# Graph attention on eight cores: stacks of q and k filled from blocks made in place in SBUF, by one SBUF-to-SBUF DMA per head, instead of through DRAM scratch and picking matmuls

## The chip, the cores and the metric

One Trainium2 chip, eight cores. Each core computes one of the eight graphs of the batch and nothing is exchanged between cores. The metric is the device time in microseconds (us) of the slowest core. Engines are called TensorE (PE), VectorE (DVE), ScalarE (ACT), GpSimd (POOL) and SyncE (SP, which issues all DMAs here).

## The reference

Two layers on x (8, 1024, 128) with an adjacency matrix adj (8, 1024, 1024) of about 1.5% ones and a full diagonal. Each layer's output is added to x and the sum is normalised.

```python
# layer 0: 8 heads of width 16
q, k, v = x @ Wq, x @ Wk, x @ Wv                      # split into heads
scores = einsum('bhqd,bhkd->bhqk', q, k) / 4
scores = where(adj[:, None] > 0, scores, -1e9)
x = layernorm(x + softmax(scores) @ v @ Wo + bo)
# layer 1: one additive head
h = x @ W.T
e = leaky_relu((h @ a1)[:, :, None] + (h @ a2)[:, None, :], 0.2)
x = layernorm(x + softmax(where(adj > 0, e, -9e15)) @ h)
```

## The kernel before

**Scores in bf16 parts.** A core keeps queries on the free axis and keys on the partitions: a score tile is one key tile of 128 by 512 or 256 queries. To get f32 accuracy from bf16 matmuls, q and k are split into three bf16 parts each (the value rounded, the rest rounded, the rest of that), and six products of parts are summed in one matmul: a head's stack has six blocks of 16 rows, 96 rows, and a 97th row of q holds a shift (minus the query's bound, plus a lift), against a row of ones in k. `KPART` and `QPART` say which part each block holds; the stacks are the tiles `kst` and `qst` (97 rows x 8 heads x 1024).

**Units.** 64 units fill the 1024 columns of a PSUM slot each. `CHUNKS` cuts the 1024 queries into 512, 256 and 256. In chunk 0 (units 0 to 31) a unit is a key tile and two heads, in chunks 1 and 2 (16 units each) a key tile and four heads. For each unit TensorE makes the scores (line 605), ScalarE takes their exp into one of `BUFFERS` = 11 tiles `weights` (line 820), and the mask is put on either by VectorE afterwards (line 1012, `weights` times `raw > 0`) or by TensorE before the exp (line 610, a second matmul with the tile `nonedge`, made from `raw` on ScalarE at line 807). The string `MASKED_BY` has one letter per unit, `s` for VectorE (51 units), `m` for TensorE (13). A context (line 630) is then eight or sixteen f32 matmuls of `weights` with the values `vst` into the PSUM tile `acc`, `CONTEXT_LAG` units behind.

**Order.** Nothing is scheduled at run time. Each engine runs its program in order, and waits on semaphores. The tables `PE_AT`, `ACT_AT` and `DVE_AT` place every other job after a unit of that engine: `ctx`, `div`, `y`, `stats`, `norm`, `x1T`, `h`, `fi` carry a finished chunk of queries through the rest of layer 0 into layer 1, `att` are its weights, `ceiling` its masks from the adjacency tiles `raw`. PSUM has three slots, used in turn by units and jobs (`Plan`: `uses`, `slot`, `holder`), and `acc`.

**The head,** all that comes before unit 0. TensorE warms up on `ones`, then `project` (line 519) makes k and q, half of the 1024 columns at a time. Per half, ScalarE copies the first part (line 775), VectorE takes it off (`take_first`, line 996), ScalarE copies the second part (line 782), VectorE makes the third (`third_part`, line 1003). GpSimd squares the first part (line 939), and TensorE sums the squares per head (`cc`, line 551) for the shift (`negshift`, line 787). The stacks are filled in two ways. The first half of q for heads 0 to 3 goes through TensorE: 16 matmuls with a picking matrix (`stack_heads`, line 536) put the blocks on the right rows in PSUM, and `lift_heads` on ScalarE and VectorE copies them to `qst` (lines 768, 989). All else goes through DRAM: SyncE sends each part to a scratch tensor (`send_part`, line 433), waits until it has landed, and loads it into the stacks in three runs of blocks per group of four heads (`load_stack`, line 445); the shift goes the same way (lines 437, 451). Between these SyncE loads the eight `raw` tiles of 512 KB. The values, `fold` (weights of layer 1) and `vsum` use `acc`; `xsum`, `spread` and `widest` on VectorE (`DVE_AT[-1]`) run ahead of the first mask.

A second program computes everything exactly in f32 if the bounds on the scores are exceeded; it doesn't run with these inputs.

Of the kernel before, what the change touches and what calls it, by code (L numbers as in the profile page):

```python
# [39 lines left out]
KPART = (0, 1, 2, 0, 1, 0)  # L40
QPART = (2, 1, 0, 1, 0, 0)
BLOCKS = len(KPART)

K_RUNS = ((0, 0, 3), (3, 0, 2), (5, 0, 1))
Q_RUNS = ((0, 0, 3), (3, 1, 2), (5, 2, 1))
# [8 lines left out]
MASKED_BY = ("sssmsssmsmssmsss" "ssssssssmssssmms" "ssmsssssssssmsss" "ssssmmssssssssmm")  # L54
# [27 lines left out]
CONTEXT_LAG = [[6, 6], [6, 6], [7, 6]]  # L82
# [17 lines left out]
class Plan:  # L100


    def __init__(self, tiles, heads, unit_cols):
# [3 lines left out]
        for c, (lo, hi) in enumerate(CHUNKS):  # L107
# [6 lines left out]
            if c == 0:  # L114

                turns.sort(key=lambda turn: (turn[0] // 2, turn[1] // HEADS))
# [34 lines left out]
def build_fast(nc, sems, needed, needed_made, out_done, x, xT, adjT, Wq, Wk, Wv, Wo, bo, W, a, out):  # L151
# [31 lines left out]
    with ExitStack() as ctx:  # L183
# [1721 lines left out]
```

## Time and profile before

| | |
|---|---|
| three runs, us | 134.38, 136.7, 133.66 (median 134.38) |
| profiled execution, us | 133.92 |
| its span on the slowest core (7), us | 132.2 |
| spans of the eight cores, us | 127.2 to 132.2 |
| PE, DVE, ACT, POOL busy, us | 113.7, 106.0, 86.5, 20.5 |
| first exp (core 7), us from the span's start | 22.09 |
| DMA packets, MB | 9343, 10.54 |

The profile is of one execution. Its rows give instructions as line of the kernel, engine, operation, tiles written and read, and shapes. Times are us from the span's start unless marked ns. "Idle before" is how long the engine stood idle ahead of the instruction, with what ended it. Instructions of one engine can overlap by some hundredths of a microsecond, so durations add up to a little more than the time they take. L12 is line 12.

### The profile page before, as it was taken

What the parts mean: (1) busy time and instruction counts of PE and PEld (TensorE: products, weight loads), DVE (VectorE), ACT (ScalarE), POOL (GpSimd) and SP (SyncE); (2) the same over time, 40 slices, a digit from 0 to 9 for tenths busy, and PEclk for the clock granted to TensorE, in tenths of its full rate; (3) what the DMA queues carried; (4) which work ended last, traced back from release to release, by engine and by line L of the source; (5) the groups of instructions that cost most, each with busy time, mean ns of one, the idle gap of its engine ahead of it and who ended that gap; (6) DMA issues with size and microseconds to landing.
All of it is one profiled execution on the core that took longest, in us unless ns stands there. A gap on an engine that the chain in (4) does not pass through costs nothing.

```text
span 132.2 us, 2438 instructions; the slowest of 8 cores (127.2 to 132.2 us)
## 1 busy us (share of the span) xinstructions
PE 113.7 (86%) x894; PEld 62.5 (47%) x894; DVE 106.0 (80%) x184; ACT 86.5 (65%) x125; POOL 20.5 (15%) x34
## 2 busy tenths in 40 slices
PE   6897975899999999999967998989999799989500
PEld 6642453522222222253725744754664399889500
DVE  4028494899897999997899979999979976797930
ACT  4227558989999999999984699597974311300070
POOL 6908600010000000000000050000040002440230
PEclk9999999999999999999999999999999999999965
DMA  2643567954589439700000000000000000000014
GB/s 37 185 175 95 184 188 179 265 214 92 129 240 397 152 85 160 201 2 0 5 0 0 0 5 0 0 0 5 0 0 7 0 0 0 7 0 0 5 45 129
DMA packets 9343, 10.54 MB, mean 80 GB/s; under 512 B 1177, under 2 KB 8038, under 8 KB 9326
## 3 DMA queue, kind: packets, MB, share of 16 engines
q1 hardware_dynamic: 9326, 10.32, 28.0%
q8 instruction: 9, 0.15, 0.6%
q14 instruction: 8, 0.07, 0.2%
HBM read 8.40 MB, written 1.92 MB: 78 GB/s over the span
## 4 chain that ended last, share of the span: by engine, by line
PE 40%; DVE 19%; ACT 12%; issue 10%; DMA 7%; POOL 5%; SPq 2%; ACTq 1%; POOLq 0%; DVEq 0%
PE acc L630 11%; DVE weights L1012 10%; PE slot L605 9%; ACT weights L820 8%; PE slot L685 5%; DMA qst<-q_scratch 4%; DMA xT_sb<-in_xT 3%; PE slot L519 3%; PE slot L610 3%; PE slot L536 2%; DVE atts L1003 2%; PE slot L670 2%; DVE stats L1042 2%; SPq L445 2%; POOL rstd L944 1%
## 5 line engine op out<-in xcount | busy, mean ns | idle before, releaser
L820 ACT ACTIVATE weights<-slot 128x1024 f32<-128x1024 f32 x64 | 62.3, 1034 | 7.9 <-PE slot L605 4.9
L1012 DVE SCALAR_TENSOR_TENSOR weights<-raw,weights 128x1024 f32<-128x1024 int32 x51 | 59.7, 1217 | 2.5 <-ACT weights L820 2.4
L605 PE MATMUL slot<-qst,kst 97*128 97x256 bf16 (+1 forms) x192 | 38.6, 309 | 3.6 <-DMA kst<-k_scratch 2.4
L630 PE MATMUL acc<-weights,vst 128*17 128x256 f32 (+1 forms) x384 | 34.0, 454 | 0.5 <-DVE weights L1012 0.4
L605 PEld LDWEIGHTS slot<-qst,kst 97*128 97x128 bf16 x192 | 16.8, 98 | 28.3 <-ACT weights L820 12.4
L944 POOL TENSOR_TENSOR rstd<-vareps,minus_half 128x2 f32<-128x2 f32 (+1 forms) x3 | 4.2, 1413 | 77.7 <-DVE vareps L1049 77.7
L685 PE MATMUL slot<-hst,atts 128*128 128x129 f32 x128 | 15.5, 276 | 0.0
L685 PEld LDWEIGHTS slot<-hst,atts 128*128 128x128 f32 x128 | 14.9, 192 | 0.3 <-issue 0.2
L630 PEld LDWEIGHTS acc<-weights,vst 128*17 128x17 f32 x384 | 7.9, 96 | 13.9 <-issue 5.8
L1087 DVE SCALAR_TENSOR_TENSOR atts<-query_exp,key_floor,ceiling 128x256 f32<-128x256 f32 (+2 forms) x20 | 12.0, 654 | 0.0
L610 PE MATMUL slot<-nonedge,minus 128*128 128x256 bf16 (+1 forms) x38 | 10.9, 313 | 0.1
L899 ACT ACTIVATE ctxn<-x,offset,rstd 128x128 f32<-128x128 f32 x6 | 2.4, 480 | 12.1 <-POOL offset L971 12.1
L996 DVE TENSOR_TENSOR atts<-slot,atts 128x512 f32<-128x512 f32 x4 | 2.7, 684 | 6.7 <-ACT atts L775 6.7
L1054 DVE TENSOR_SCALAR ceiling<-raw 128x1024 bf16<-128x1024 int32 x8 | 5.4, 685 | 0.7 <-DMA raw<-in_adjT 0.7
L807 ACT ACTIVATE nonedge<-raw,cutoff 128x1024 bf16<-128x1024 int32 x4 | 4.7, 1165 | 1.4 <-DMA raw<-in_adjT 1.4
L939 POOL TENSOR_TENSOR atts<-atts 128x512 bf16<-128x512 bf16 x4 | 4.9, 1260 | 3.8 <-ACT atts L775 3.8
L775 ACT ACTIVATE atts<-slot 128x512 bf16<-128x512 f32 x4 | 2.3, 591 | 4.8 <-PE slot L519 4.8
L706 PE MATMUL acc<-ones 128*128 128x128 f32 x18 | 4.2, 430 | 1.1 <-POOL ones L913 1.1
L610 PEld LDWEIGHTS slot<-nonedge,minus 128*128 128x128 bf16 x38 | 3.7, 98 | 2.3 <-ACT nonedge L807 0.6
L536 PE MATMUL slot<-atts,pick_q 128*97 128x512 bf16 x16 | 3.8, 382 | 1.0 <-DVE atts L1003 1.0
L854 ACT ACTIVATE xT_sb<-slot 128x256 f32<-128x256 f32 (+1 forms) x3 | 1.4, 455 | 4.7 <-PE slot L663 4.7
L706 PEld LDWEIGHTS acc<-ones 128*128 128x128 f32 x18 | 3.9, 330 | 1.1 <-POOL ones L913 1.1
(126 smaller groups left out, 103.0 us busy)
## 6 DMA issues: line engine op xcount, KB each, us to landing
raw<-in_adjT SPq DMA_DIRECT2D x8, 512.0 KB, 6.6
k_scratch<-atts SPq DMA_DIRECT2D x6, 128.0 KB
kst<-k_scratch SPq DMA_DIRECT2D x4, 192.0 KB, 3.4
qst<-q_scratch SPq DMA_DIRECT2D x3, 192.0 KB, 4.1
xT_sb<-in_xT SPq DMA_DIRECT2D x2, 256.0 KB, 4.4
kst<-k_scratch SPq DMA_DIRECT2D x4, 128.0 KB, 3.5
x_sb<-in_x SPq DMA_DIRECT2D x1, 512.0 KB, 11.0
qst<-q_scratch SPq DMA_DIRECT2D x3, 128.0 KB, 4.2
```

The lines of the kernel that those rows point to most:

```text
L536: mm = pe.matmul(ps[0:SROWS, n * HALF:(n + 1) * HALF], pick_q[:, 2 * i + n, at], (squares[0] if at == 3 else parts[0][:, at])[:, 0:HALF], ...
L605: mm = pe.matmul(ps[:, i * w:(i + 1) * w], kst[:, h0 + i, t * 128:(t + 1) * 128], qst[:, h0 + i, cols_of[c]], start=True, stop=not by_pe)
L610: mm = pe.matmul(ps[:, i * w:(i + 1) * w], minus[:], nonedge[:, MASK_TILES.index(t), cols_of[c]], start=False, stop=True)
L630: mm = pe.matmul(acc[VW * i:VW * i + HD + 1, g * HALF:g * HALF + w], vst[:, t, g * HG + i], weights[:, u % BUFFERS, at:at + w], start=(t = ...
L685: mm = pe.matmul(out_place[k], atts[:, j, k * 128:(k + 1) * 128], hst[:, j], start=lead not in banks_begun, stop=(j == T - 1 and k == last))
L706: pe.matmul(acc[:, 0:128], ones[:], ones[:], **kw)
L820: act.activation(weights[:, u % BUFFERS], place(("unit", u))[:], ACT.Exp, scale=SCALE).then_inc(exp_done, 1)
L939: pool.tensor_tensor(squares[s][:, cols], p0, p0, ALU.mult).then_inc(squares_made[s], 1)
L944: pool.tensor_tensor(rstd[:, tt], vareps[:, tt], minus_half[:, tt], ALU.pow).then_inc(rstd_made, 1)
L1012: dve.scalar_tensor_tensor(out=to, in0=raw[:, t, cols_of[c]].unsqueeze(1).to_broadcast([128, per, w]), scalar=0.0, in1=to, op0=ALU.is_gt, ...
L1054: dve.tensor_scalar(ceiling[:, t], raw[:, t], 0, CEILING, ALU.is_gt, ALU.mult).then_inc(ceiling_made[t], 1)
L1087: dve.scalar_tensor_tensor(out=atts[:, j, lo:hi], in0=query_exp[:, lo:hi], scalar=key_floor[:, j:j + 1], in1=ceiling[:, j, lo:hi], op0=ALU ...
```

## The change

- The six blocks of a head now lie in one tile, `parts[s]` (128 rows x 6 blocks x 1024), in the order `KPART` = (0, 0, 0, 1, 1, 2), `QPART` = (0, 1, 2, 0, 1, 0). ScalarE and VectorE write each part into its first block, and VectorE copies it to its others (`copy_part`). Both tiles share memory with `atts` and the last `weights` buffer, hence two more waits.
- SyncE loads a head's stack with one DMA per half of the columns, from `parts` to `kst` or `qst`, 16 rows x 6 blocks to 96 rows (`load_pair`, two heads): 32 DMAs of 96 KB. The shift goes from `negshift` to row 97 of `qst` in one DMA per half. `send_part`, `send_shift`, `load_stack` and the DRAM tensors go, as do `stack_heads`, `lift_heads` and the picking matrices.
- The squares move from GpSimd to VectorE.
- q and k of a half of the columns share a PSUM slot; the values, `fold` and `vsum` each get a slot of the rota; the sums of squares go to `acc`. `clear` writes all of `acc` once: it takes the place of most of the warm-up and of two zeroing matmuls, and `FILLERS` = 3 more are issued after the values.
- Chunk 0 takes key tiles 0 to 3 with heads 0 to 3, then with heads 4 to 7, then key tiles 4 to 7 (`FIRST_TILES` = 4); before it went through all heads after every two key tiles.
- `BUFFERS` is 12; `MASKED_BY` has 52 `s` and 12 `m`; the tables of jobs and `CONTEXT_LAG` are changed. `widest`, `xsum`, `spread` on VectorE and `mask1` and half of the shift on ScalarE move behind the first units.
- The order of SyncE's transfers is new; `raw[1]` is now ahead of all stack loads.

The diff, cut to its core:

```diff
-KPART = (0, 1, 2, 0, 1, 0)
-QPART = (2, 1, 0, 1, 0, 0)
+KPART = (0, 0, 0, 1, 1, 2)
+QPART = (0, 1, 2, 0, 1, 0)
-MASKED_BY = ("sssmsssmsmssmsss" "ssssssssmssssmms" "ssmsssssssssmsss" "ssssmmssssssssmm")
+MASKED_BY = ("sssmsssssmsmssms" "ssssmsmsssssssms" "sssmssssssssssss" "ssssmmssssssssmm")
...
 PE_AT = {
+    1: [("cc", 0)], 6: [("fold", 0)], 10: [("vsum", 0)], 40: [("ctx", 0)], 42: [("ctxT", 0)], 43: [("wo", 0)],
...
 ACT_AT = {
+    1: [("shift", 0), ("mask1", 0)], 6: [("folded", 0)], 7: [("mask2", 0)], 13: [("mask6", 0)], 28: [("mask7", 0)],
...
 DVE_AT = {
+    1: [("widest", 0)], 2: [("xsum", 0)], 3: [("spread", 0)], 7: [("usq", 0), ("ceiling2", 0)],
+    8: [("lengths", 0)], 11: [("ceiling0", 0), ("ceiling3", 0), ("ceiling6", 0)], 14: [("ceiling5", 0)],
+    21: [("ceiling1", 0)], 22: [("too_far", 0)], 25: [("ceiling7", 0)], 28: [("bias", 0)],
+    38: [("div", 0), ("ceiling4", 0)], 41: [("y", 0), ("stats", 0)], 43: [("norm", 0)], 45: [("needed", 0)],
+    47: [("h", 0)], 49: [("att0", 0)], 50: [("att1", 0)], 52: [("div", 1)], 57: [("y", 1), ("stats", 1)],
...
+FIRST_TILES = 4
+FILLERS = 3
-CONTEXT_LAG = [[6, 6], [6, 6], [7, 6]]
+CONTEXT_LAG = [[4, 7], [7, 6], [6, 6]]
...
-                turns.sort(key=lambda turn: (turn[0] // 2, turn[1] // HEADS))
+                turns.sort(key=lambda turn: (turn[0] // FIRST_TILES, turn[1] // HEADS, turn[0] // 2, turn[1]))
...
-    BUFFERS = 11
+    BUFFERS = 12
...
+        parts = [atts[:, 3 * s:3 * s + 3].rearrange("p t n -> p (t n)").bitcast(BF16).rearrange("p (b n) -> p b n", b=BLOCKS)
                  for s in range(2)]
...
+            def load_pair(s, i, c):
+
+                stack = (qst, kst)[s]
+                sp.wait_ge(blocks_made[s], c + 1)
+                for h in (2 * i, 2 * i + 1):
+                    sp.dma_start(stack[0:KROWS, h, halves[c]], parts[s][h * HD:(h + 1) * HD, :, halves[c]]).then_inc(stack_in[s, i, c], 16)
...
             load_raw(0)
...
             load_raw(1)
+            load_pair(1, 0, 0)
+            load_pair(0, 0, 0)
             load_shift(0)
+            load_pair(1, 1, 0)
+            load_pair(0, 1, 0)
+            load_pair(1, 2, 0)
+            load_pair(1, 3, 0)
             load_raw(2)
+            load_pair(0, 2, 0)
             load_raw(3)
+            load_pair(0, 3, 0)
+            load_raw(4)
+            load_pair(1, 0, 1)
+            load_pair(1, 1, 1)
+            load_raw(5)
+            load_pair(1, 2, 1)
+            load_pair(1, 3, 1)
+            load_raw(6)
             load_shift(1)
+            for i in range(H // 2):
+                load_pair(0, i, 1)
+            load_raw(7)
+            load_x()
...
+            def clear(c):
+
+                pe.matmul(acc[:, halves[c]].rearrange("p (i n) -> p i n", n=128), ones[:], ones[:].unsqueeze(1).to_broadcast([128, HALF // 128, 128]), **kw)
...
-            for _ in range(9):
+            clear(0)
+            clear(1)
+            for _ in range(2):
                 pe.matmul(acc[:, 0:128], ones[:], ones[:], **kw)
...
-            for i in range(HG // 2):
-                stack_heads(i)
-            all_square_sums()
+            square_sums(0, 0)
             values()
+            for _ in range(FILLERS):
+                clear(1)
...
             first_part(0, 1)
-            lift_heads(0)
+            make_shift(0)
+            copy_values()
             second_part(1, 1)
             second_part(0, 1)
-            make_shift()
...
+            def copy_part(s, c, part):
+
+                blocks = [b for b, i in enumerate((QPART, KPART)[s]) if i == part]
+                if part == 1:
+                    dve.wait_ge(part1_made[s], c + 1)
+                to = slice(blocks[1], blocks[-1] + 1, blocks[-1] - blocks[-2] if len(blocks) > 2 else 1)
+                return dve.tensor_copy(parts[s][:, to, halves[c]],
+                                       parts[s][:, blocks[0]:blocks[0] + 1, halves[c]].to_broadcast([128, len(blocks) - 1, HALF]))
...
             take_first(1, 0)
+            copy_part(1, 0, 0)
             take_first(0, 0)
+            square(0, 0)
             third_part(1, 0)
+            copy_part(0, 0, 0)
             third_part(0, 0)
             take_first(1, 1)
             take_first(0, 1)
-            lift_heads(1)
+            square(0, 1)
+            square(1, 0)
+            square(1, 1)
+            copy_part(1, 1, 0)
+            third_part(1, 1)
+            copy_part(0, 1, 0)
+            third_part(0, 1)
```

`third_part` now ends with `copy_part(s, c, 1)`, whose increment of `blocks_made` is what `load_pair` waits for.

## Rows read from the trace of the kernel before

**Rows 1.** the list of cores: span and mean granted TensorE clock

```profile
core 5: 127.2 us, clock 0.986
...
core 7: 132.2 us, clock 0.979
```

**Rows 2.** the page, costliest groups: busy us, mean ns, idle before and its releaser

```profile
L1012 DVE SCALAR_TENSOR_TENSOR weights<-raw,weights 128x1024 f32<-128x1024 int32 x51 | 59.7, 1217 | 2.5 <-ACT weights L820 2.4
```

**Rows 3.** timeline of core 7, unit phase: start us, us, engine, operation, count [idle]

```profile
35.69 9.75 ACT L820 ACTIVATE weights<-slot 128x1024 f32<-128x1024 f32 x10 [0.26 <-PE slot L610]
...
64.32 4.62 DVE L1012 SCALAR_TENSOR_TENSOR weights<-raw,weights 128x1024 f32<-128x1024 int32 x4
68.86 0.35 DVE L1026 RECIPROCAL rden<-slot 128x32 f32<-128x32 f32 x1
```

**Rows 4.** core 7, who waited for whom: us in total, times, longest

```profile
DVE weights L1012 <- ACT weights L820: 2.4, 2, 1.8
DVE x L1064 <- POOL rstd L944: 2.3, 3, 0.9
...
DVE x_sb L1060 <- DMA bo_all<-in_bo: 1.2, 1, 1.2
...
DVE ceiling L1054 <- DMA raw<-in_adjT: 0.7, 1, 0.7
```

**Rows 5.** timeline of core 7, the head

```profile
5.86 2.04 PE L519 MATMUL slot<-xT_sb,wk 128*128 128x512 f32 x2 [0.60 <-DMA xT_sb<-in_xT]
...
10.28 0.69 DVE L996 TENSOR_TENSOR atts<-slot,atts 128x512 f32<-128x512 f32 x1 [1.01 <-ACT atts L775]
10.40 4.93 POOL L939 TENSOR_TENSOR atts<-atts 128x512 bf16<-128x512 bf16 x4 [3.76 <-ACT atts L775]
...
10.87 1.02 PE L519 MATMUL slot<-xT_sb,wq 128*128 128x512 f32 x2
...
10.89 2.55 DVE L1003 TENSOR_TENSOR atts<-atts 128x512 bf16<-128x512 f32 x2
...
18.56 1.35 SPq L445 DMA_DIRECT2D kst<-k_scratch  x3
...
21.46 1.02 PE L605 MATMUL slot<-qst,kst 97*128 97x512 bf16 x4 [2.44 <-DMA kst<-k_scratch]
...
22.09 1.94 ACT L820 ACTIVATE weights<-slot 128x1024 f32<-128x1024 f32 x2 [0.37 <-PE slot L605]
...
23.21 1.22 DVE L1012 SCALAR_TENSOR_TENSOR weights<-raw,weights 128x1024 f32<-128x1024 int32 x1 [1.79 <-ACT weights L820]
```

**Rows 6.** timeline of core 5, VectorE, the same operation as 68.86 on core 7

```profile
63.77 0.35 DVE L1026 RECIPROCAL rden<-slot 128x32 f32<-128x32 f32 x1
```

**Rows 7.** groups of VectorE by form on core 7

```profile
L1054 DVE TENSOR_SCALAR ceiling<-raw 128x1024 bf16<-128x1024 int32 x8 | 5.4, 685 | 0.7 <-DMA raw<-in_adjT 0.7
...
L1122 DVE TENSOR_REDUCE xsum<-xT_sb 128x1 f32<-128x1024 f32 x1 | 1.2, 1209 | 0.0
...
L1115 DVE COPY awide<-acol 128x128 f32<-128x128 f32 x1 | 0.2, 218 | 0.0
```

**Rows 8.** DMA issues of core 7: count, KB each, median us to landing

```profile
raw<-in_adjT SPq DMA_DIRECT2D x8, 512.0 KB, 6.6
...
qst<-q_scratch SPq DMA_DIRECT2D x3, 128.0 KB, 4.2
...
out<-ctxn SPq DMA_DIRECT2D x1, 128.0 KB, 2.1
```

**Rows 9.** core 7 by stretch: last three columns are clock, DMA share, GB/s

```profile
32.80:33.80 1.00, 1.00 (x8) 0.33 (x10) 1.00 (x1) 1.00 (x2) 0.00 (x0) 1.00 0.68 101
...
40.50:42.50 2.00, 2.00 (x20) 0.44 (x12) 1.29 (x2) 1.99 (x4) 0.00 (x0) 1.00 1.00 410
...
50.20:51.20 1.00, 1.00 (x10) 0.15 (x10) 1.00 (x2) 1.00 (x2) 0.00 (x0) 1.00 0.97 191
```

More of the change, by code:

```diff
@@ L136, in __init__ @@
         self.contexts_to = {key: i + 1 for i, key in enumerate(contexts)}
-        uses = [("job", use) for use in (("k", 0), ("q", 0), ("heads", 0), ("heads", 1), ("cc", 0))]
-        uses += [(kind, what) for kind, what in self.steps
-                 if kind == "unit" or kind == "job" and what[0] not in ("fold", "vsum")]
+        uses = [("job", use) for use in (("qk", 0), ("qk", 1), ("v", 0))]
+        uses += [(kind, what) for kind, what in self.steps if kind == "unit" or kind == "job" and what[0] != "cc"]
         uses += [("job", ("tail", i)) for i in range(3)]
@@ L299, in build_fast @@
         acc_read = sem("acc_read")
-        picks_made = sem("picks_made")
-        heads_made = [sem(f"heads{i}_made") for i in range(HG // 2)]
         wqk_in = [sem("wq_in"), sem("wk_in")]
@@ L363, in free_for @@
             name, c = what
-            if name in ("q", "k"):
-                return [(rest_made["qk".index(name)], 2)]
-            return [(heads_made[c], 1)] if name == "heads" else [(taken[name], c + 1)]
+            if name == "qk":
+                return [(rest_made[0], c + 1), (rest_made[1], c + 1)]
+            return [(setup_copied, 1)] if name == "fold" else [(taken[name], c + 1)]
         att_jobs = []
@@ L435, in send_shift @@
-            def send_shift():
-                sp.wait_ge(negshift_made, 1)
-                sp.dma_start(shift_scratch, negshift[:]).then_inc(shift_out, 16)
-            def load_stack(s, g, c):
-                heads = slice(g * HG, (g + 1) * HG)
-                stack, runs = (qst, Q_RUNS) if s == 0 else (kst, K_RUNS)
-                sp.wait_ge(parts_out[s][c], 48)
-                for r, i, n in runs:
-                    sp.dma_start(stack[r * HD:(r + n) * HD, heads, halves[c]],
-                                 scratch[s][heads, i:i + n, :, halves[c]].rearrange("h i d n -> (i d) h n")).then_inc(stack_in[s, g, c], 16)
@@ L566, in fold_second_layer @@
-                pe.matmul(acc[:, 386:387], dencol[:].rearrange("p h w -> p (h w)"), ones[:, 0:1], **kw).then_inc(setup_mm, 1)
+                ps = place(("job", ("fold", 0)))
+                pe.transpose(ps[:, 0:D], w_of[:], ident[:])
+                pe.matmul(ps[:, D:D + 2], w_of[:], acol[:], **kw)
+                pe.matmul(ps[:, 256:256 + D], w_of[:], awide[:], **kw).then_inc(full["fold"], 1)
             def values():
@@ L782, in second_part, with make_shift @@
-                act.activation(parts[s][:, 1, cols], rest[s][:, cols], ACT.Copy).then_inc(parts_made[s], 1)
-            def make_shift():
-                act.wait_ge(full["cc"], 4)
-                act.activation(negshift[:], place(("job", ("cc", 0)))[0:H], ACT.Identity, bias=lift[:],
+                at = KPART.index(1) if s == 1 else QPART.index(1)
+                act.activation(parts[s][:, at, halves[c]], rest[s][:, halves[c]], ACT.Copy).then_inc(part1_made[s], 1)
+            def make_shift(c):
+                act.wait_ge(full["cc"], c + 1)
+                act.activation(negshift[:, halves[c]], acc[0:H, halves[c]], ACT.Identity, bias=lift[:],
```

252 lines of the change are left out of this document (81 added, 171 removed), and 10 rows, old and new, of tables (ACT_AT, DVE_AT).

## The prediction

> **What bounds the kernel now.** I read the list of cores first: the span is that of the slowest core, 7, and core 5 ends 5.0 us before it with the same program [rows 1]. The page's costliest groups then name the engines that work through the same 64 units: beside ScalarE's exps and TensorE's scores and contexts, VectorE's mask, 51 x 1.217 [rows 2]. Instructions overlap a little, so I price by pitch, from the timeline: 10 exps in 9.75 us (0.97 each), and 4 masks from 64.32 to the next instruction at 68.86 (1.14 each) [rows 3]. A unit thus costs 0.97 us on ScalarE; a masked one 1.14 on VectorE, plus all of VectorE's side work. VectorE should be the tightest, and the waits confirm it: from its first mask (23.21) to its first `div` (68.86, 45.65 us later) it waits only 0.6 for an exp (the 2.4 less the 1.8 ahead of the first mask), 0.7 for `raw` and 1.2 for `bo_all`, 2.5 us in all [rows 3 to 5].
>
> Before 22.09 there is no exp at all: that is the head the change rebuilds. In it TensorE waits 2.4 us for `kst` out of DRAM before the first scores at 21.46 [rows 5]. Two cores of one execution show what an earlier head is worth: on core 5 `div` begins at 63.77, on core 7 at 68.86, 5.1 us apart, and their spans differ by 5.0 [rows 1, 3, 6]. So what is won at `div` 0 arrives at the end in full. I do the sum on VectorE of core 7, up to `div` 0.
>
> **The head, VectorE.** Until `take_first` of q at 10.28 nothing changes that matters; the new copy of k's block stands in a gap of about one microsecond. The warm-up has 1280 columns where it had 1152, a tenth more; the first projection's 0.60 us wait for `xT` covers that [rows 5]. Then come, per half, squares, two copies of a part, and the third part. A `take_first` or a lone `third_part` lasts 0.69, with some 0.63 from start to start [rows 5]. The two `third_part`s now at 10.89 take 2.55 together beside POOL's squares (the POOL row at 10.40); alone they would take 1.3, so taking the squares from POOL returns 1.2 us [rows 5].
>
> The in-place copies and bf16 squares are not in the trace. From above: as slow as the reduction over 1024 elements, 1.21; from below: the COPY of 128 elements, 0.22. The nearest row, one source, 1024 elements, bf16 out, is `ceiling`, 0.685, 0.6 in sequence; for 512 elements I go between it and the small COPY, 0.42, 0.36 in sequence [rows 7]. A square I price as a `third_part`, 0.63. Then: 10.28 + take 0.63 + square 0.63 + third k 0.63 + copy 0.42 = k's first half ready at 12.6; + copy 0.6 + third 0.63 + copy 0.42 = q ready at 14.2. Then two takes (1.26), three squares (1.9), and twice copy, third, copy (3.2): VectorE is free for the first mask at 20.5, against 23.21. ScalarE keeps up: it has two part copies per half and operand, as before.
>
> The Trainium skill ("VectorE: DVE Perf Modes", section "The perf-mode tier table (the rule you actually need)") has dense bf16 SBUF copies at four times and bf16 `tensor_tensor` at twice the base rate. No row here shows either. By it VectorE would be free at about 18.3.
>
> **The head, transfers and TensorE.** SyncE issues three transfers in 1.35 us, 0.45 each [rows 5]. The second q transfer of heads 0 and 1 goes out at 14.65. Landing of an SBUF-to-SBUF transfer has no row; the bounds are 2.1 (`out`, 128 KB) and 4.2 (a `qst` load behind others) [rows 8], so 16.8 to 18.9. A projection, 512 f32 columns, takes at most the 1.02 at 10.87 [rows 5]; `values`, 1024 columns, is two of those, from 12.3 (the squares' sums) to 14.3, and the three fillers are three more, to at most 17.4: that is inside the landing's bounds, so the fillers cost 0.6 at the low bound and nothing else. First exp 0.63 after the first scores (21.46 to 22.09): 18.0 to 19.5. Its end, 19.0 to 20.5, is not after 20.5, so the landing is covered by VectorE's backlog. The picking matmuls, both `lift_heads` and ScalarE's picks come off the head and are inside these times.
>
> **What moves into the unit phase.** `widest` (1.21 like `xsum`, and two links: 1.6), `xsum` (1.2 [rows 7], 1.1 in sequence), `spread` (0.3) ran before the first mask and now run between masks; one `third_part` (0.6) leaves: +2.4 us. Both orders have 31 masks up to unit 38 and the same seven ceilings. Gone: the `bo_all` wait (the x load is issued some 15 us earlier, as the writes to DRAM fall away, and is wanted at the same time), the wait for an exp, and the raw wait if rows land as below. VectorE's `div` 0 then begins at 20.5 + (45.65 - 2.5) + 2.4 = 66.05, against 68.86: 2.8 us earlier. ScalarE reaches the end of exp 38 at 18.3 + 39 x 0.97 + `shift` 0.55 + four masks 4.2 + `folded` 0.7 + `acc` 1.2 = 62.8; it isn't the bound even if it loses 1.3 to `fold`, which TensorE holds at step 6 until `spread` is done (20.5 + three masks 3.4 + 1.6 + 1.1 + 0.2 = 26.8, ScalarE there at 26.4). Queued behind `fold` on TensorE are the scores of unit 7 and on; three slots of scores and VectorE's own queue cover it.
>
> After `div` 0: one more mask than before (52 for 51), +1.14; two masks instead of one stand between `stats` and `norm`, which covers the 0.9 us wait for POOL's `rstd` [rows 4]: -0.9. The twelfth weights buffer and the removed masking matmul relieve ScalarE and TensorE, not VectorE: nothing. From unit 48 on the orders agree. Sum: -2.8 + 1.1 - 0.9 = -2.6.
>
> **The transfers as a load.** 32 head transfers of 96 KB, all from 16 partitions. With the queue full (share 0.97), the present q loads move 191 GB/s, 0.5 us for the 98 thousand bytes of a head. The bounds: 0.45, the issue; and 0.97, from the second in which the tail of k loads, mostly runs into 16 partitions, moves 101 GB/s [rows 9]. I take 0.5, since it is the row with full engines. Raw tiles move at 410 GB/s, 1.3 us each. `raw[6]` stands behind 24 heads and four tiles: with about a microsecond before the data move and one after, it lands at 13.8 + 24 x 0.5 + 5 x 1.3 + 1 = 33.3. Its reader on VectorE, `ceiling6` at unit 11, comes at 20.5 + nine masks 10.2 + the jobs between 5.4 = 36.1; ScalarE's `mask6` at about 36. `raw[3]` (issue 21.1 + 6.6 median = 27.7 [rows 8]) is wanted by mask 5 at 28.1 (four masks and 3.0 of jobs after 20.5). Both are in time, the second barely.
>
> **Rivals.**
> 1. *Cheap copies.* VectorE is free when exp 0 ends, 19.3. Then `raw[3]` is late by 0.8, since mask 5 asks at 26.9: `div` 0 at 19.3 + 45.55 + 0.8 = 65.65, 0.4 ahead of the forecast: 130.9. For it: bf16 halves the bytes. Against: no such row. The tier table of the Trainium skill's "VectorE: DVE Perf Modes" speaks for this one.
> 2. *Dear copies.* At 1.21 for 1024 elements and 0.69 for 512 the head grows by 4 x 0.6 + 4 x 0.27 = 3.5: free at 24.0, `div` 0 at 69.6: 134.8. A `fold` or `raw` wait that VectorE does feel would end at the same place.
> 3. *Slower: reads from 16 partitions.* At 0.97 a head `raw[6]` lands at 44.6, 8.5 us after `ceiling6` asks, and VectorE is the bound: 131.3 + 8.5 = 139.8. It begins to cost above 0.6 a head, and takes back the whole gain at about 0.73. For it: the 101 GB/s row. Against: two neighbouring heads lie on different partitions, and in the row the engines are only 0.68 busy.
> The Trainium skill ("SBUF — State Buffer", section "Door 1: The DMA port swizzle (why `[64,N]` ≈ `[32,N]`)") bears on rival 3: 16 partitions reach four of sixteen ports, measured there at 104 GB/s, and two transfers hardly overlap. By it a head takes about 0.94 and the kernel, by this sum, about 139; no row here reads from 16 partitions, so whether the trace agrees is open.
>
> **The numbers.** The profiled execution took 133.92 us: 132.2 of span and 1.7 around it. 133.92 - 2.6 = 131.3. The median of the three runs, 134.38, stands 0.46 above that execution; I forecast 131.5. Chances: forecast with row prices 0.37 (its own range 129.5 to 133), cheap copies 0.23, dear copies or new waits 0.21, slow reads 0.19. A measurement of this kernel can tell about 2% from no change. Faster by over 2% (under 131.7): most of the first two cases, 0.47. Within 2%: the rest of them, rival 2, and rival 3 below 0.86 a head: 0.37. Slower: 0.16. The range runs from 129.2, below cheap copies with no raw wait, into rival 3 at 137.0.
>
> **What would show it.** First exp at 17.5 to 19.5 on the slowest core. First mask at 19 to 20.5 (24: rival 2). A bf16 copy of 1024 elements at 0.69; 0.4 is rival 1, 1.2 rival 2. VectorE's wait for `raw` under 1 us in all; 5 or more is rival 3, to be seen at `ceiling6`. `div` 0 at 65.5 to 66.5. If `div` 0 comes there and the end does not follow, the step from `div` to the end is wrong.

## The result, and the profile after

The changed kernel takes 138.15 us (median of 4 runs, 137.04 to 139.09); the kernel before, run beside it, 134.06 (4 runs, 133.66 to 136.7). The ratio is 1.029, with a 95% interval of 1.017 to 1.041: slower, though a slowdown of under 2% isn't ruled out; 131.5 us was forecast and 137.0 was the upper end.

In some executions, whatever the kernel, the cores of one die had a lower clock than the others (down to 0.81, and then some 8 us more) or the whole run took over 1.5% longer than the kernel's fastest, so a median below that holds such runs is marked *, the undisturbed runs stand beside it, and the ratios are of undisturbed runs alone.

First the list of cores (span, mean granted TensorE clock), against [rows 1]:

```profile
core 2: 130.2 us, clock 0.977
core 3: 135.6 us, clock 0.935
...
core 7: 133.9 us, clock 0.948
```

The profiled execution took 137.58 us. Core 3 is the slowest, core 7 is 1.7 us longer than before, core 2 is shorter than core 7 was before. The clock fell with the time: before, core 7 had 0.979.

**The head** came out better than forecast. Timeline of core 7, against [rows 5]:

```profile
8.75 0.42 DVE L942 COPY atts<-atts 128x1024 bf16<-128x1024 bf16 x1
9.08 0.68 DVE L933 TENSOR_TENSOR atts<-slot,atts 128x512 f32<-128x512 f32 x1
9.68 0.42 DVE L928 TENSOR_TENSOR atts<-atts 128x512 bf16<-128x512 bf16 x1
...
11.75 0.29 DVE L942 COPY atts<-atts 128x512 bf16<-128x512 bf16 x1
...
18.01 1.22 DVE L959 SCALAR_TENSOR_TENSOR weights<-raw,weights 128x1024 f32<-128x1024 int32 x1 [1.49 <-ACT weights L770]
```

```profile
16.24 1.02 PE L566 MATMUL slot<-qst,kst 97*128 97x512 bf16 x4 [1.15 <-DMA qst<-negshift]
```

```profile
16.87 1.94 ACT L770 ACTIVATE weights<-slot 128x1024 f32<-128x1024 f32 x2 [2.25 <-PE slot L566]
```

First exp at 16.87, 5.2 us earlier than at 22.09; first mask at 18.01, not 23.21. Before that mask VectorE is idle for 1.49 us: its copies are done, it waits for the exp.

**Then 5.2 us are lost again, and 1.6 more.** `div` 0 begins at 70.44 (before 68.86). From the first mask to it are 52.43 us, before 45.65. The timeline of VectorE on core 7, against [rows 3]:

```profile
55.23 4.62 DVE L959 SCALAR_TENSOR_TENSOR weights<-raw,weights 128x1024 f32<-128x1024 int32 x4
62.53 1.23 DVE L959 SCALAR_TENSOR_TENSOR weights<-raw,weights 128x1024 f32<-128x1024 int32 x1 [2.67 <-ACT weights L770]
64.93 2.36 DVE L959 SCALAR_TENSOR_TENSOR weights<-raw,weights 128x1024 f32<-128x1024 int32 x2 [1.18 <-ACT weights L770]
68.05 1.23 DVE L959 SCALAR_TENSOR_TENSOR weights<-raw,weights 128x1024 f32<-128x1024 int32 x1 [0.75 <-ACT weights L770]
70.44 0.36 DVE L973 RECIPROCAL rden<-slot 128x32 f32<-128x32 f32 x1 [1.17 <-PE slot L611]
```

Four waits, 5.77 us; in its last 14 us before `div` 0 the kernel before had none for an exp, only 1.2 us for `bo_all`. ScalarE on the same core shows the first cause, and the stretches of 2 us (busy time of PE, PEld, DVE, ACT, POOL, then clock, DMA share, GB/s) show the second:

```profile
51.51 4.69 ACT L770 ACTIVATE weights<-slot 128x1024 f32<-128x1024 f32 x5
61.40 1.94 ACT L770 ACTIVATE weights<-slot 128x1024 f32<-128x1024 f32 x2 [5.21 <-remote]
```

```profile
56.00:58.00 2.00, 2.00 (x20) 1.03 (x18) 2.00 (x3) 0.20 (x1) 0.00 (x0) 1.00 0.02 0
58.00:60.00 2.00, 0.28 (x4) 0.00 (x0) 1.86 (x2) 0.00 (x0) 0.00 (x0) 1.00 0.00 0
60.00:62.00 2.00, 0.00 (x0) 0.00 (x0) 0.00 (x0) 0.60 (x1) 0.00 (x0) 0.96 0.00 0
62.00:64.00 2.00, 1.52 (x7) 0.88 (x8) 1.23 (x1) 2.00 (x4) 0.00 (x0) 0.50 0.00 0
64.00:66.00 2.00, 2.00 (x11) 0.15 (x8) 1.07 (x1) 1.75 (x2) 0.00 (x0) 0.50 0.00 0
66.00:68.00 2.00, 2.00 (x12) 1.04 (x8) 1.29 (x2) 1.66 (x3) 0.00 (x0) 0.50 0.00 0
68.00:70.00 2.00, 2.00 (x23) 1.13 (x23) 1.23 (x1) 1.77 (x2) 0.00 (x0) 0.83 0.04 8
```

ScalarE stops for 5.21 us before exp 34, although TensorE had gone through the scores of that unit by 56 us and its buffer had been free since before 53. The profile calls the releaser "remote": the awaited semaphore was not counted up when its instruction ended. The trace's semaphore events give the delay: the last matmul of unit 33 ended at 54.44 and was counted at 54.46, that of unit 34 ended at 55.97 and was counted only at 61.38, and exp 34 began 0.02 us later. Then TensorE, which had stood idle, gets 0.50 of its clock (1.2 GHz) from 62 to 69 us, and the next masks wait for exps that wait for slow scores.

Around such a delay the trace records no semaphore event at all, of any engine, for some microseconds. I call this stretch the silence. Here is the longest one between 50 and 76 us, worked out from those events, as length@start in us for cores 0 to 7 (where nothing is held up, the longest is 0.8 us):

```
before       0.7@71 1.4@71 0.6@72 2.3@71 0.8@70 1.1@69 2.8@67 0.8@73
after        2.5@59 4.6@58 3.5@59 4.2@59 2.9@57 4.7@56 3.1@57 4.3@57
flags_late   6.5@67 7.6@67 3.6@68 4.9@69 5.0@66 6.5@66 4.3@65 5.3@66
early_write  5.2@59 7.9@57 1.9@62 0.6@62 4.8@58 3.9@62 5.0@60 6.7@59
both128      1.1@61 0.9@51 4.1@57 5.7@57 4.9@58 5.3@58 4.9@60 4.8@59
flags_32     0.8@56 0.6@53 0.8@62 0.6@66 0.8@56 0.8@65 0.7@52 0.8@63
flags_eight  0.8@56 0.8@66 0.8@57 0.8@57 0.8@61 0.8@58 0.8@56 0.8@56
flags_none   0.8@56 0.8@54 0.8@56 0.8@54 0.8@57 0.8@55 0.8@56 0.8@55
```

The length is that of a gap in the record, not of the hold-up itself. Some events are missing from it: on core 7 of the changed kernel three masks end at 57.59, 58.72 and 59.86, and none of them is ever recorded (50 events of VectorE's semaphore, 53 in `flags_eight` and `flags_none`). So it is shown that TensorE's events came up to 5.4 us late on this core, but not that no semaphore moved at all.

(The names from the third on are the experiments below.) In both kernels the silence, where it is over 1 us, follows 9 to 14 us behind the issue of one small transfer: the test whether the exact program must run writes 128 flags, 4 bytes from each partition, to DRAM and reads them back as a row. The rows of SyncE on cores 7 and 3:

```profile
46.78 0.33 SPq L469 DMA_DIRECT2D flag_scratch<-too_far  x1
53.56 0.26 SPq L471 DMA_DIRECT2D too_far_row<-flag_scratch  x1
```

```profile
49.81 0.33 SPq L469 DMA_DIRECT2D flag_scratch<-too_far  x1
62.87 0.26 SPq L471 DMA_DIRECT2D too_far_row<-flag_scratch  x1
```

The second row of each is issued when the write has been confirmed: after 6.8 and 13.1 us. On core 7 the 144 packets of the write had all started by 47.84, 1.1 us after the issue, so it is the confirmation that takes long. On core 3 the silence (58.9 to 63.1 us) began before the reading back was issued, so the reading back doesn't start it. The change moved this test in VectorE's order from unit 28 to unit 22 (`too_far` in the diff); the prediction counted it as one of the jobs that stay the same.

**A smaller loss is the adjacency tiles.** Core 3 of the changed kernel, waits of VectorE in the timeline:

```profile
26.72 3.50 DVE L959 SCALAR_TENSOR_TENSOR weights<-raw,weights 128x1024 f32<-128x1024 int32 x3 [2.04 <-DMA raw<-in_adjT]
...
38.31 0.69 DVE L1001 TENSOR_SCALAR ceiling<-raw 128x1024 bf16<-128x1024 int32 x1 [2.52 <-DMA raw<-in_adjT]
```

4.56 us on core 3; on core 7 the same two cost 0.95 and 0.55 us. The kernel before made the ceiling of tile 6 after unit 17, the changed kernel makes it after unit 11.

### The profile page after: what moved, and what is told of

It is laid out like the page before. It is cut to its first block, busy times and chain, and to the rows that moved or that the text cites. A ratio compares the mean times of both kernels' runs of the same rounds, so it can differ in the third digit from the quotient of the medians.

```text
span 135.6 us, 2389 instructions; the slowest of 8 cores (130.2 to 135.6 us)
## 1 busy us (share of the span) xinstructions
PE 116.4 (86%) x868; PEld 59.9 (44%) x868; DVE 107.1 (79%) x192; ACT 84.1 (62%) x118; POOL 15.8 (12%) x30
## 4 chain that ended last, share of the span: by engine, by line
PE 36%; DVE 17%; issue 13%; ACT 12%; SPq 7%; DMA 5%; POOL 4%; another core or an unknown queue 3%; ACTq 1%; POOLq 0%; DVEq 0%
PE acc L592 10%; ACT weights L770 8%; DVE weights L959 8%; PE slot L566 8%; SPq L422 6%; PE slot L647 5%; DMA raw<-in_adjT 5%; PE acc L508 3%; DVE stats L989 2%; PE slot L632 2%; PE slot L571 2%; PE slot L635 1%; ACT ctxn L848 1%; PE slot L611 1%
## 5 line engine op out<-in xcount | busy, mean ns | idle before, releaser
L959 DVE SCALAR_TENSOR_TENSOR weights<-raw,weights 128x1024 f32<-128x1024 int32 x52 | 61.1, 1218 | 6.9 <-ACT weights L770 4.8
L566 PE MATMUL slot<-qst,kst 97*128 97x256 bf16 (+1 forms) x192 | 40.5, 326 | 6.1 <-ACT weights L770 3.1
L592 PE MATMUL acc<-weights,vst 128*17 128x256 f32 (+1 forms) x384 | 36.5, 478 | 1.6 <-DVE weights L959 1.5
L566 PEld LDWEIGHTS slot<-qst,kst 97*128 97x128 bf16 x192 | 17.5, 102 | 31.7 <-ACT weights L770 12.1
L592 PEld LDWEIGHTS acc<-weights,vst 128*17 128x17 f32 x384 | 7.8, 97 | 16.6 <-issue 7.3
L508 PE MATMUL acc<-ones 128*128 128x512 f32 x10 | 6.5, 796 | 1.1 <-POOL ones L862 1.1
L933 DVE TENSOR_TENSOR weights<-slot,atts 128x512 f32<-128x512 f32 x2 | 1.4, 686 | 5.5 <-ACT atts L722 5.5
L780 ACT ACTIVATE ctxT<-acc,vbias 128x256 f32<-128x256 f32 (+1 forms) x6 | 3.2, 547 | 1.9 <-PE acc L592 1.9
L892 POOL TENSOR_TENSOR uroot<-unorm,half 128x1 f32<-128x1 f32 x1 | 0.6, 564 | 26.6 <-DVE denbias L1081 26.6
L508 PEld LDWEIGHTS acc<-ones 128*128 128x128 f32 x10 | 2.2, 244 | 3.0 <-issue 2.0
## 6 DMA issues: line engine op xcount, KB each, us to landing
out<-ctxn SPq DMA_DIRECT2D x1, 128.0 KB, 2.1
```

Of the source, the lines that this page charges most:

```text
L508: pe.matmul(acc[:, halves[c]].rearrange("p (i n) -> p i n", n=128), ones[:], ones[:].unsqueeze(1).to_broadcast([128, HALF // 128, 128]), **kw)
L566: mm = pe.matmul(ps[:, i * w:(i + 1) * w], kst[:, h0 + i, t * 128:(t + 1) * 128], qst[:, h0 + i, cols_of[c]], start=True, stop=not by_pe)
L592: mm = pe.matmul(acc[VW * i:VW * i + HD + 1, g * HALF:g * HALF + w], vst[:, t, g * HG + i], weights[:, u % BUFFERS, at:at + w], start=(t = ...
L959: dve.scalar_tensor_tensor(out=to, in0=raw[:, t, cols_of[c]].unsqueeze(1).to_broadcast([128, per, w]), scalar=0.0, in1=to, op0=ALU.is_gt, ...
```

## The experiments

Theory F: the flags' write is the cause of the silence, and the silence with the slow clock behind it is why the kernel is slower. Its rival U: the pause belongs to that place of the program (in the expectations the silence is called a hold-up of all updates). Spans and positions are of each kernel's profiled execution; medians are of all its runs.

**1. The flags' test back at unit 28** (`flags_late`).

```diff
-    21: [("ceiling1", 0)], 22: [("too_far", 0)], 25: [("ceiling7", 0)], 28: [("bias", 0)],
+    21: [("ceiling1", 0)], 25: [("ceiling7", 0)], 28: [("bias", 0), ("too_far", 0)],
```

> Changed kernel with one job moved: the flags' test (`too_far`) stands after unit 28 as it did before the change, not after unit 22. Theory F (the flags' write to DRAM, 144 packets of 4 bytes whose completions come 7 to 11 us after the issue, holds up every semaphore update of the core for 2.5 to 4.7 us; TensorE falls idle in it and then gets 0.50 of its clock): the hold-up moves with the issue, from 56 to 63 us to about 66 to 72 us; exps 34 and 35 run on time; `div` of core 7 at 65.5 to 68; 133.5 to 136.5 us. Rival U (the stall belongs to that place of the program: code loading, the ring of buffers, the place of the contexts): the pause stays before exp 34 or 35 at 56 to 63 us, 3 to 5 us long, and the time stays at 138 +- 1 us.

141.2 us*, the undisturbed run 141.4. The silence moved with the write, from 56 to 59 us to 65 to 69 us, so the place is F's. But it became longer, 3.6 to 7.6 us, and the time did not fall: that the test moved from unit 28 to 22 is not what made the kernel slower. Core 5, VectorE:

```profile
61.01 5.76 DVE L959 SCALAR_TENSOR_TENSOR weights<-raw,weights 128x1024 f32<-128x1024 int32 x5
72.61 0.36 DVE L973 RECIPROCAL rden<-slot 128x32 f32<-128x32 f32 x1 [5.84 <-remote]
```

Exps 34 and 35 ran on time here, and `div` 0 itself waited 5.84 us. On core 7, where `div` began at 62.89 and ahead of the silence, the span was 129.4. The expected 133.5 to 136.5 us was wrong: I had taken the length of the silence as fixed.

**2. Eight flags** (`flags_eight`). The same edit on the kernel before is `before_eight`.

```diff
-        flag_scratch = nc.dram_tensor("flag_scratch", [1, 128], I32, kind="Internal").ap()
+        flag_scratch = nc.dram_tensor("flag_scratch", [1, H], I32, kind="Internal").ap()
-            sp.dma_start(flag_scratch.rearrange("o h -> h o"), too_far[:]).then_inc(flags_out, 16)
+            sp.dma_start(flag_scratch.rearrange("o h -> h o"), too_far[0:H]).then_inc(flags_out, 16)
-        too_far_row = sb("too_far_row", [1, 128], I32)
+        too_far_row = sb("too_far_row", [1, H], I32)
```

> Changed kernel that writes and reads back 8 flags, not 128 (all 128 rows hold the same margin but the first 8, which also hold the heads' slack, so no information is lost). Theory F: if the number of 4-byte packets is what holds the updates up, the pause before exp 34 or 35 falls from 3 to 5 us to under 0.5 us, no granted clock of 0.50 stands at 60 to 70 us, and the time is 132 to 134.5 us. If any round trip through DRAM does it, the pause stays and so does the time (138 +- 1 us). Rival U: 138 +- 1 us.

142.68 us*, the undisturbed runs 135.33 and 135.88; the kernel before on that chip 137.57*, undisturbed 135.48 and 136.71. The silence is gone on all eight cores, and the way through DRAM is short. SyncE, then ScalarE, then two stretches of core 3:

```profile
49.66 0.31 SPq L469 DMA_DIRECT2D flag_scratch<-too_far  x1
50.95 0.21 SPq L471 DMA_DIRECT2D too_far_row<-flag_scratch  x1
```

```profile
54.37 6.53 ACT L770 ACTIVATE weights<-slot 128x1024 f32<-128x1024 f32 x7
60.69 0.77 ACT L780 ACTIVATE ctxT<-acc,vbias 128x512 f32<-128x512 f32 x1
61.26 2.03 ACT L770 ACTIVATE weights<-slot 128x1024 f32<-128x1024 f32 x2
```

```profile
62.00:64.00 2.00, 2.00 (x18) 0.83 (x16) 2.00 (x3) 2.00 (x4) 0.00 (x0) 1.00 0.00 0
64.00:66.00 2.00, 2.00 (x26) 1.36 (x26) 2.00 (x2) 2.00 (x3) 0.00 (x0) 1.00 0.04 8
```

The write is confirmed after 1.3 us instead of 6.6 to 16.6 (over all cores of the kernels with 128 flags), exps 34 and 35 follow without a gap, and the clock stays at 1.00 (2.4 GHz). `div` 0 of core 7 begins at 66.10. The time is about 1 us above the range that F gave; part of what remains is in experiment 5. Why the confirmation takes so long with 128 flags no run shows. The Trainium skill ("DMA: Bandwidth & Descriptors", section "🔬 Anatomy of one DMA — SWDGE (gpsimd) path") puts most of a transfer's fixed time on confirming that the last byte has landed, longest where the target is HBM; it tells this of a transfer issued by GpSimd, and here SyncE issues. The 6.6 to 16.6 us seen here go far beyond its 2 us; 8 flags to the same DRAM took 1.2 to 1.3 us, so the target alone doesn't make the difference, and no run here writes the flags anywhere else.

**3. No way through DRAM at all** (`flags_none`).

```diff
-            sp.dma_start(flag_scratch.rearrange("o h -> h o"), too_far[:]).then_inc(flags_out, 16)
-            sp.wait_ge(flags_out, 16)
-            sp.dma_start(too_far_row[:], flag_scratch).then_inc(flags_in, 16)
...
-                dve.wait_ge(flags_in, 16)
-                dve.tensor_reduce(needed[:], too_far_row[:], AX_X, ALU.max).then_inc(needed_made, 1)
+                dve.memset(needed[:], 0).then_inc(needed_made, 1)
```

> Changed kernel without the flags' write to DRAM and without the load back; the value that tells whether the exact part must run is set to 0 on VectorE (left out: the test's way through DRAM). Theory F: no pause before exps 34 and 35, no hold-up of all semaphore updates above 1.2 us between 30 and 100 us, TensorE's clock at 1.00 in 55 to 100 us, `div` of core 7 at 64 to 66.5, time 131.5 to 134 us: 4 to 6 us below the changed kernel. Rival U: pause and time stay, 138 +- 1 us.

139.4 us* (4 runs), the undisturbed run 132.38, one more without a core near 0.81 at 135.34; in the first the spans are 127.1 to 130.4 and `div` 0 of core 7 is at 65.09. As F had it: 5.2 us below the 137.58 us of the changed kernel's profiled execution. U falls. This kernel loads its raw tiles as `flags_eight` does, so the 3 us between 132.38 and 135.33 are not explained by the flags; one or two undisturbed runs each are too few to say more.

**4. The kernel before with eight flags** (`before_eight`).

> Kernel before with the same cut to 8 flags. Its flags leave at 58.6 us and a hold-up of 1.1 to 2.8 us of all updates stands at 67 to 71 us on five of its eight cores, near `div`. Theory F: these go, time 132.5 to 134.5 us, that is 0 to 1.5 us below the kernel before, so the flags cost the changed kernel more than they cost the kernel before. Rival U: no difference, 134 +- 0.5 us.

134.84 us* (10 runs), ratio to the kernel before 0.992, interval 0.983 to 1.001. Its own silences of up to 2.8 us at 67 to 71 us are gone, for a gain of 0.8%, not told apart from nothing. In the kernel before the write was issued at 54 to 59 us and the silence came 4 to 5 us behind `div` 0, not ahead of it. Core 6 shows the longest, with a wait of 1.83 us ahead of an exp at 70.34 where the others near it are 0.3 to 0.5:

```profile
67.48 1.02 ACT L820 ACTIVATE weights<-slot 128x1024 f32<-128x1024 f32 x1 [0.47 <-PE slot L610]
70.34 1.94 ACT L820 ACTIVATE weights<-slot 128x1024 f32<-128x1024 f32 x2 [1.83 <-PE slot L605]
```

On equal terms, eight flags in both and on one chip, the change is worth nothing yet, rather a loss: 135.33 and 135.88 against five undisturbed runs from 133.19 to 135.08.

**5. The adjacency tiles** (`raw_early8`, `ceil_late8`, `both8`), all with eight flags. The first edit is that of `raw_early8`, the second that of `ceil_late8`; `both8` has both.

```diff
             load_pair(0, 1, 0)
+            load_raw(2)
+            load_raw(3)
             load_pair(1, 2, 0)
             load_pair(1, 3, 0)
-            load_raw(2)
             load_pair(0, 2, 0)
-            load_raw(3)
```

```diff
-    7: [("mask2", 0)], 13: [("mask6", 0)]
+    7: [("mask2", 0)], 17: [("mask6", 0)]
-    11: [("ceiling0", 0), ("ceiling3", 0), ("ceiling6", 0)], 14: [("ceiling5", 0)],
+    11: [("ceiling0", 0), ("ceiling3", 0)], 14: [("ceiling5", 0)], 17: [("ceiling6", 0)],
```

> Changed kernel with 8 flags; raw tiles 2 and 3 are issued before the key stacks of heads 4 to 7 and the query stack of heads 4 and 5, not after or between them. They should land at about 22.5 and 24 us where they landed at 24.7 and 27.8 us on core 3. Theory R: the waits before the masks of tiles 2 and 3 (0.4 to 0.8 and 1.2 to 2.1 us with 8 flags) go, `div` comes 1 to 2 us earlier, 133 to 134.5 us. Rival S: the stacks of heads 4 to 7 come 1.2 us later and TensorE or ScalarE waits for them at unit 8 instead; 135 +- 1 us.

134.22 us* (4 runs), the undisturbed run 132.5. On core 1 the waits at masks 4 and 5 shrank from 2.4 us with eight flags to 0.8, but the one at `ceiling6` grew to 4.8: what is won earlier is only waited for later, on the cores where tile 6 is late. `div` 0 of that core stayed at 70.07, against 69.99. Theory R, that the raw waits are the rest of the loss, is right about the place, but this move alone gave this core nothing.

> Changed kernel with 8 flags; only the ceiling and the mask of tile 6 go to unit 17 (VectorE) and unit 17 (ScalarE), from 11 and 13. Theory R: the wait of 1.0 to 4.0 us for raw tile 6 at 36 to 40 us goes, `div` comes 1 to 2.5 us earlier, 133 to 134.5 us. Rival S: the wait comes back elsewhere (TensorE lacks the mask of tile 6 at unit 20), 135 +- 1 us.

134.33 us* (4 runs), undisturbed 133.17 and 133.45, ratio to the kernel before 0.980, interval 0.970 to 0.989. This puts the ceiling of tile 6 back where the kernel before had it. The wait at tile 6 is gone from all cores and `div` 0 comes at 64.3 to 65.8 on seven; the eighth, core 4, waited 2.6 us for a raw tile at 27.2, had 0.50 of the clock from 29.2 to 39.5 and reached `div` 0 at 69.74.

> Changed kernel with 8 flags, and both moves of the next two kernels together: raw tiles 2 and 3 are fetched ahead of the key stacks of heads 4 to 7, and the ceiling and mask of tile 6 are made after unit 17, not after units 11 and 13. Theory R (what is left of the loss after the flags are cut is VectorE waiting for raw tiles 2, 3 and 6, 3.3 to 7.8 us of idle time a core between first mask and `div`): idle time of VectorE in that stretch 1 to 2.5 us a core, `div` of the slowest core at 64 to 66 us, time 131 to 133.5 us, which is below the kernel before. Rival S (those waits are slack that another engine would fill: TensorE's clock of 0.50 at 18 to 24 us and its order of contexts bound the phase): idle time stays at 3 us or more, now behind ScalarE or TensorE, 134 to 136 us.

132.15 us* (6 runs, 129.99 to 132.86), undisturbed 129.99 and 130.92; the kernel before on that chip 136.4*, undisturbed 135.01 to 137.02. The ratio is 0.959, interval 0.949 to 0.969. This version beats both kernels. `div` 0 begins at 63.5 to 66.7. Core 1, whom VectorE waited for in `flags_eight` and in `both8` (us in total, times, longest):

```profile
DVE ceiling L1001 <- DMA raw<-in_adjT: 4.0, 1, 4.0
DVE weights L959 <- ACT weights L770: 2.6, 2, 1.4
DVE weights L959 <- DMA raw<-in_adjT: 2.4, 2, 2.1
```

```profile
DVE weights L959 <- ACT weights L770: 3.6, 5, 1.4
DVE x L1011 <- POOL rstd L885: 1.2, 2, 0.6
```

6.4 us of waiting for `raw` went and came back as 1.0 us of waiting for exps; the core's span fell from 133.4 to 128.5 us. Rival S falls: most of the waiting did not come back.

**6. Those moves with all 128 flags** (`both128`).

> The fastest version so far (raw tiles 2 and 3 fetched earlier, ceiling and mask of tile 6 after unit 17) with all 128 flags put back. Theory F (the write of 128 flags of 4 bytes costs by itself, whatever the raw tiles do): a hold-up of all updates of 2.5 us or more returns at 55 to 65 us on most cores, TensorE's clock is 0.50 after it, and the time is 134.5 to 138 us, 3 to 5 us over the version with 8 flags (132.15 us). Rival (the hold-up only hurt because the raw waits had used up the lead of the exps): 132 to 133.5 us.

137.68 us* (5 runs), undisturbed 137.41 to 137.68, ratio to the kernel before 1.013, interval 1.006 to 1.020. `both8` stood at 0.959, each against the kernel before on its own chip: the 120 flags more cost 5.4% of the time of the kernel before. Core 5, ScalarE:

```profile
53.06 4.69 ACT L770 ACTIVATE weights<-slot 128x1024 f32<-128x1024 f32 x5
63.06 1.94 ACT L770 ACTIVATE weights<-slot 128x1024 f32<-128x1024 f32 x2 [5.31 <-remote]
```

Six cores had a silence of 4.1 us or more. Core 0, which had only 1.1 us of it, ended at 127.4, like a core of `both8`. Core 1 had none (0.9 us) and still ended at 134.1: its TensorE had 0.50 of the clock from 30.2 to 40.4 us, long before the silence of the others. So not every long core is the flags' work, but the write costs by itself, whatever the raw tiles do.

**7. 32 flags** (`flags_32`).

> Changed kernel that writes 32 flags, not 128 or 8. If the length of the hold-up goes with the number of 4-byte packets: completions 2 to 3 us after the issue, hold-up 0.8 to 1.5 us, time near that with 8 flags (135 us). If there is a step (several packets to each of the 16 DMA engines), the hold-up is 2.5 us or more and the time is 137 to 139 us.

135.39 us* (2 runs), the undisturbed run 134.3. Neither side is right in full: confirmation took 3.2 to 8.3 us, as long as with 128 on some cores, but no core had a silence over 0.8 us. A late confirmation alone costs nothing that shows here, since nothing but a test at `needed` waits for it; the silence does.

**8. An early write to DRAM** (`early_write`), with 128 flags.

```diff
             load_shift(0)
+            sp.dma_start(early_scratch, negshift[:, halves[0]]).then_inc(early_out, 16)
             load_pair(1, 1, 0)
```

> Changed kernel with all its 128 flags, and one more write to DRAM of 4 KB (half of the shifts, which nobody reads) at about 14 us. The kernel before wrote its parts to DRAM early and its hold-up at 67 to 71 us was 1.1 to 2.8 us long; the changed kernel's flags are its first write to DRAM and their hold-up is 2.5 to 4.7 us. If being the first write is what makes it long, it is under 2.8 us on all cores here, and the completions come within 7 us. If the many 4-byte pieces do it by themselves, 2.5 to 5 us as in the changed kernel.

141.38 us* (3 runs), the undisturbed run 142.17. There are silences of 1.9 to 7.9 us on seven cores and none over 0.8 on core 3, whose span was 128.0. So it isn't that the flags are the first write. Why the kernel before had a shorter silence or none, and `flags_late` with the write at the same time of 54 to 60 us a longer one, stays open.

**9. One filler more** (`fill4`, on `both8`).

```diff
-FILLERS = 3
+FILLERS = 4
```

> The fastest version so far with one more filler matmul (0.46 us) on TensorE ahead of unit 0, where it stood idle for 0.4 to 1.1 us before the granted clock fell to 0.50 at 18 to 20 us on seven of eight cores (core 4 of that run had no fall, and the smallest span, 127.1 us). Theory C (that idle time is what the fall follows, and the fall costs 1 to 3 us of exps that start late): fewer cores show 0.50 at 18 to 25 us, time 130.5 to 132 us. Rival: the idle time of 1.3 to 1.9 us between units 1 and 2 (waiting for the query stack of heads 2 and 3) is enough for the fall, nothing changes, 132 +- 0.7 us.

132.39 us*, undisturbed 131.33 and 132.76, against 129.99 and 130.92 for `both8` on another chip: no gain is seen. Cores 4, 5 and 6 had no clock of 0.50 in the unit phase, `both8` had one such core; whether the filler did that is not settled by one profile each. But the cores of this one profile show how much later `div` 0 comes with the slow clock:

```
core   TensorE at 0.50 (us)   VectorE idle, first mask to div 0   div 0 at
4, 5, 6   none                1.3                                 62.6 to 63.8
1, 2, 3   3.4 us, from 19-20   1.4 to 1.7                          63.3 to 64.0
7         6.8 us, 19.1-25.9   3.0                                 64.9
0         10.2 us, 20.1-30.3  4.6                                 67.5
```

Beside the cores without it, 3.4 us at 1.2 GHz early in the unit phase go with 0.1 to 0.4 us more of idle time on VectorE, 10.2 us with 3.3. The idle time is nearly all waiting for exps; that all of it comes of the clock is inferred.

## Why the prediction was wrong, point by point

- **What bounds the kernel, and that a gain at `div` 0 reaches the end: right.** From `div` 0 to the end of the span core 7 took 133.9 - 70.4 = 63.5 us; before, 132.2 - 68.9 = 63.3. The forecast had +0.2. One of its terms can be checked by itself: the waits for POOL's `rstd` ahead of `x` fell from 2.3 to 1.2 us, forecast -0.9.
- **The price of the copies and squares: missed by size, in the good direction.** 1024 bf16 elements took 0.42 us, not 0.6 to 0.69, 512 took 0.29, not 0.42, and a square 0.42, not 0.63. That is rival 1. VectorE was free at 16.5 (18.01 less the 1.49 of waiting), where 20.5 was forecast. Some 2.8 us of this are the sizes; the other 1.2 are that `take_first` of q began at 9.08 and not at 10.28, which the prediction had as unchanged. First exp and first mask, 16.87 and 18.01, came ahead of the ranges named for them. The tier table of the Trainium skill's "VectorE: DVE Perf Modes" spoke for cheap copies; here the trace agrees in direction: the copy is 2.9 times as fast as the reduction over 1024 elements (1.21), the square 1.6 times as fast as the subtraction with an f32 source (0.69).
- **Landing of the first stacks: right in its length.** On core 7 the second q transfer was issued at 12.95, not 14.65, and had landed at 15.71 (2.8 us, inside 2.1 to 4.2). But the first scores waited last for another transfer, the shift, issued at 13.57 and landed at 15.89, for which the prediction had no term.
- **Work moved into the unit phase, +2.4 us: right.** From first mask to `div` 0, with 31 masks in both, VectorE is busy for 44.95 us after and 42.55 before.
- **"Gone: ... the wait for an exp": this is the step that failed.** The sum put this wait, and any new one, at nothing. Core 7 was idle for 7.47 us between first mask and `div` 0 (3.1 before), 5.77 of them in or behind the silence and the slow clock. With the 2.4 us of more work, these 4.4 us of more idle time took back the 5.2 us of the earlier start and 1.6 more. What the runs showed in place of the zero is the hold-up behind the write of 128 flags: I asked of every job what it costs on its engine and never what the transfer it starts does. That `too_far` moved by six units is not the reason, since `flags_late` moved it back and was no faster. Why the write hurts this kernel more than the one before, which has the same write, stays open beyond this: in the kernel before the silence was absent on four cores, at most 2.8 us long, and came behind `div` 0. Without those 5.77 us `div` 0 would be at 64.7 and the time near 132 (an estimate), which is where the undisturbed run of `flags_none` is (65.1, 132.38).
- **"The raw wait" gone: half wrong.** Tile 6 was to land at 33.3 and was waited for until 35.3 on core 7 and 38.3 on core 3. Two terms of that sum were mis-sized. The first is the issue of a head's transfer: SyncE needs 2.46 us for four, 0.62 each, not 0.45 (first row below), so the heads ahead of the raw tiles are paced by the issue and not by the 0.5 us of the sum. The second is the transfers behind them. From the issue of `raw[2]` (19.41 on core 7, 18.36 on core 3) to tile 6 stand twelve heads and five raw tiles, 13.5 us by the sum; they took 15.9 us on core 7 and 19.9 on core 3, with the DMA engines full on both (the two stretches are of core 7, then core 3). Why core 3 moved less no run shows.

```profile
16.91 2.46 SPq L422 DMA_DIRECT2D kst<-atts  x4
```

```profile
30.00:32.00 2.00, 1.89 (x16) 1.30 (x13) 2.00 (x6) 1.42 (x2) 0.00 (x0) 1.00 1.04 313
```

```profile
30.00:32.00 2.00, 2.00 (x13) 0.94 (x5) 2.00 (x4) 0.00 (x0) 0.00 (x0) 0.50 1.06 255
```

- **Rival 3, the only one that ended slower: not what happened.** 16-partition reads at 0.97 a head would have put `ceiling6` at 44.6, and it was waited for until 35.3 to 38.3. With transfers issued every 0.62 us and two neighbouring ones landing 0.6 to 0.7 us apart (13.80 and 14.50, 17.16 and 17.78 on core 7), 96 KB move at about 150 GB/s (an estimate from these times). The Trainium skill's "SBUF — State Buffer", section "Door 1: The DMA port swizzle (why `[64,N]` ≈ `[32,N]`)", has 104 GB/s for one transfer from 16 partitions; these transfers, of neighbouring heads on different partitions, were not held to it.
- **"ScalarE ... isn't the bound even if it loses 1.3 to `fold`": right about `fold`** (it waited 0.59 us there), but there was no allowance for TensorE losing half its clock after an idle time. Nothing in the trace of before forbade it: its granted clock was 0.50 on core 2 and core 0 between 20 and 31 us.
- **The range** had an upper end made of one rival and no term for a new wait of another kind. The chances had "new waits" beside the dear copies, 0.21 for both, but with no mechanism and no size. The signs named were worth having: first exp and first mask early and a copy at 0.42 us speak for rival 1, the wait for `raw` between 1 and 5 us is neither the forecast nor rival 3, and `div` 0 at 70.4 with early masks fits none of the three.

## What to carry to other kernels

When a kernel is rearranged, follow what every job sends: a transfer of a few hundred bytes can do more than the engine time of the job. Write flags out from as few partitions as hold information; here 8 instead of 128 were worth 5.4% between `both128` and `both8`. And when an engine's wait has no releaser in the profile, compare the end of the awaited instruction with the time at which its semaphore was counted before blaming the schedule around it, and look whether events are missing there.

## What the runs showed of the hardware

- A DRAM write of 128 pieces of 4 bytes, one from each partition, is confirmed 6.6 to 16.6 us after its issue, and a stretch of 1 us or more without any recorded semaphore event goes with it on 30 of the 32 cores of the four profiled kernels that make the stacks in place and write 128 flags, 2.5 to 7.9 us long on 28 of them, and on 4 of 8 cores of the kernel before. With 32 pieces confirmation takes 3.2 to 8.3 us and there is no silence; with 8 it takes 1.2 to 1.3 us. In such a stretch TensorE's events came up to 5.4 us late on core 7 of the changed kernel, and some of VectorE's are missing from the record. What is held up, and why at 128, is not shown.
- After TensorE had stood idle in the silence it got 1.2 GHz for 3.4 or 6.8 us on seven of eight cores, and VectorE waited for another 3 us: on core 7, 2.67 us of its waiting belong to the silence and 3.10 to what follows.
- A dense bf16 copy of 1024 elements took 0.42 us on VectorE, a bf16 square of 512 0.42, and a subtraction with an f32 source of 512 still 0.69.
